# The first context batch of a perceiver layer: loaded ahead, turned between value fills, with the query weights prepared first

## What was changed

In `prepare`, SP loads the first half of x, then Wq in two column halves, then the second half of x, then Wk; Wv gets the second half of `raw` once Wq is split. DVE works on the first four row tiles and both halves of Wq before it touches the second half of x, and PE issues the first three query products before it turns tile 4. The splits of Wk and Wv move between the query products, and all four stores of them (2 MiB each) go on ACT's queue, at products 3, 6, 8 and 11. Eight context tiles are loaded by SP ahead of the fourth `q_split` store, into the room that the rows of x leave. The block ends without a wait for its stores.

In `cross_attention`, SP waits for the weight stores and loads the first value weights, then waits for the query stores and loads the other eight tiles, without staging (all 16 have a place in the room of the keys). PE turns four tiles into the banks of the scores, and then alternates: one value fill, two turns.

```
+class FirstContext:
+    def __init__(self, nc, key_space, sem):
+        self.rows = nc.alloc_sbuf_tensor_at("ctx_first", [P, ST, D], F32, offset=key_space)
+        self.landed = [sem("ctx_first0"), sem("ctx_first1"), sem("ctx_first2")]
...
+    def load(self, sp, ctx, u):
+        sp.dma_start(self.rows[:, u, :], ctx[0, P * u:P * u + P, :]).then_inc(self.landed[max(u // 4 - 1, 0)], 16)
+    def wait(self, pe, u):
+        pe.wait_ge(self.landed[max(u // 4 - 1, 0)], 64 if u >= ST // 2 else 128)
 # prepare, SP
+            x_load(0)
+            for c in range(2):
+                sp.dma_start(raw[:, 1, :, 512 * c:512 * c + 512],
+                             wq.rearrange("(t p) h k -> p t (h k)", p=P)[:, :, 512 * c:512 * c + 512]).then_inc(wq_in[c], 16)
+            x_load(1)
...
+            w_load(0, wk)
+            sp.wait_ge(wq_lo, 2)
+            w_load(1, wv)
             for n in range(16):
+                if n == 3:
+                    sp.wait_ge(normed, B)
+                    for u in range(ST // 2):
+                        first.load(sp, ctx, u)
                 sp.wait_ge(q_parts, n + 1)
...
-            sp.wait_ge(w_out, 64)
-            for n in range(4):
-                sp.wait_ge(q_out[n], 16 * 4)
 # prepare, DVE
+            statistics(0)
+            deviations(0)
+            normalise(0)
+            normalise(1)
+            weights_lo(0)
+            lo(0)
...
+            weights_lo(1)
             for n in range(16):
+                if n == 0:
+                    statistics(1)
+                if n == 1:
+                    deviations(1)
+                    normalise(4)
+                    normalise(5)
...
+                if n in (4, 6, 8, 9):
+                    other_lo((4, 6, 8, 9).index(n))
 # prepare, ACT
+            def split_out(k, part):
+                act.wait_ge(w_lo if part else w_hi, 2 * k + 2)
+                act.dma_start((wk_split, wv_split)[k][part], w_p[:, k, part, :, :].bitcast(F32)).then_inc(w_out, 16)
...
+                if n in (1, 2):
+                    other_hi(n - 1)
+                if n == 3:
+                    split_out(0, 0)
...
+                if n == 6:
+                    split_out(1, 0)
+                if n == 8:
+                    split_out(0, 1)
+                if n == 11:
+                    split_out(1, 1)
 # cross_attention, the order of the first pieces; SP
+    def first_turn(u):
+        return u if u < 4 else u + u // 2 - 1
+    def first_fill(m):
+        return min(4 + 3 * m, ST + m)
+            sp.wait_ge(first.w_out, 64)
+            wv_load(sp, 0)
+            for n in range(4):
+                sp.wait_ge(first.q_out[n], 16 * 4)
+            for u in range(ST // 2, ST):
+                ctx_load(sp, 0, u)
 # cross_attention, ACT
+            act.wait_ge(first.w_out, 64)
+            for no, turn, n in FIRST_ORDER:
```

More of the change, by code:

```diff
@@ L77, in fill_no @@
         return m if last else m + 2 * min(max(m - FIRST_CTX + 1, 0), ST // 2)
+    def first_turn(u):
+        return u if u < 4 else u + u // 2 - 1
+    def first_fill(m):
+        return min(4 + 3 * m, ST + m)
+    FIRST_ORDER = sorted([(first_turn(u), True, u) for u in range(ST)] + [(first_fill(m), False, m) for m in range(16)])
     def ctx_no(u):
@@ L269, in ctx_fill, with first_ctx_fill, first_vk_fill @@
                 last.then_inc(filled, 1)
+            def first_ctx_fill(u):
+                first.wait(pe, u)
+                if u >= 4:
+                    pe.wait_ge(fill_lo, first_turn(u - 4) + 1)
+                for t in range(DT):
+                    last = nc.tensor.transpose(pS[:, 512 * (u % 4) + P * t:512 * (u % 4) + P * t + P],
+                                               first.rows[:, u, P * t:P * t + P], ident[:, :])
+                last.then_inc(filled, 1)
+            def first_vk_fill(m):
+                i, j = m // 4, m % 4
+                if m == 0:
+                    pe.wait_ge(wv_in, 32)
+                if j == 0 and i >= 2:
+                    pe.wait_ge(wk_in[i - 2], 32)
+                if i < 2:
+                    pe.wait_ge(fill_lo, max(first_turn(2 * m + 1), first_fill(m - 2) if m >= 2 else 0) + 1)
+                    v_fill(0, j, i)
+                else:
+                    pe.wait_ge(fill_lo, first_fill(m - 2) + 1)
+                    k_fill(i - 2, j)
             def edge_fill(b, u):
-                pe.wait_ge(ctx_in[u % NS], 16 * (ST // NS * (b + 1) + u // NS + 1))
+                pe.wait_ge(ctx_in[u % NS], 16 * (ST // NS * b + u // NS + 1))
                 pe.wait_ge(exped, 64 * b + 4 * (FIRST_CTX // 4 + 1) + u + 1)
@@ L318, in score @@
                     pe.wait_ge(fill_lo, PRO + PER * b + ctx_no(3) + 1)
-                if h or not first[0]:
+                if h or not fresh[0]:
                     pe.wait_ge(exped, 64 * b + 4 * h)
@@ L353, in weigh @@
                 last.then_inc(weighed, 1)
-            first = [True]
+            fresh = [True]
             def batch(b, last):
@@ L390, in batch @@
                 weigh(b, XH - 1, 3)
[L392 to L402, removed]
+            for _, turn, n in FIRST_ORDER:
+                if turn:
+                    first_ctx_fill(n)
+                    continue
+                if n == 14:
                     score(0, 0)
-                    first[0] = False
-                bank[0] = m % 2
-                fill(ST + m - 1, 0, m // 4, m % 4)
+                    fresh[0] = False
+                bank[0] = n % 2
+                first_vk_fill(n)
             for b in range(batches - 1):
@@ L412, in _, with first_hi_ctx @@
         def _(act):
+            def first_hi_ctx(u):
+                act.wait_ge(filled, first_turn(u) + 1)
+                nc.scalar.copy(ctx_hi[:, :, P * u:P * u + P],
+                               pS[:, 512 * (u % 4):512 * (u % 4) + 512].rearrange("p (t s) -> p t s", t=DT)).then_inc(fill_hi, 1)
             def fill_hi_ctx(no, bk_, u):
@@ L486, in _ @@
             act.sem_inc(o_copied, 1)
[L487 to L492, removed]
+            act.wait_ge(first.w_out, 64)
+            for no, turn, n in FIRST_ORDER:
+                if turn:
+                    first_hi_ctx(n)
+                    continue
+                if n == 8:
+                    act.wait_ge(bias_in, 32)
+                fill_hi_vk(no, n % 2, 0, n // 4, n % 4)
+                if n == 14:
                     for c in range(NCH):
@@ L583, in _ @@
             dve.sem_inc(scale_out, 16)
[L584 to L588, removed]
+            for no, turn, n in FIRST_ORDER:
+                if turn:
+                    first_lo_ctx(n)
+                    continue
+                if n == 8:
+                    dve.wait_ge(bias_in, 32)
+                if n == 14:
                     maxima(0, 0)
-                fill_lo_vk(ST + m, m % 2, 0, m // 4, m % 4)
+                fill_lo_vk(no, n % 2, 0, n // 4, n % 4)
             for b in range(batches - 1):
@@ L610, in norm_steps, with prepare @@
     step(nc.vector.bn_aggr(mv[:, t, :], stats[:, t, :]))
-def prepare(nc, x, wq, bq, wk, wv, ident, wk_split, wv_split, q_split, used):
+class FirstContext:
+    def __init__(self, nc, key_space, sem):
+        self.rows = nc.alloc_sbuf_tensor_at("ctx_first", [P, ST, D], F32, offset=key_space)
+        self.landed = [sem("ctx_first0"), sem("ctx_first1"), sem("ctx_first2")]
+        self.w_out = sem("p_w_out")
+        self.q_out = [sem(f"p_q_out{n}") for n in range(4)]
+    def load(self, sp, ctx, u):
+        sp.dma_start(self.rows[:, u, :], ctx[0, P * u:P * u + P, :]).then_inc(self.landed[max(u // 4 - 1, 0)], 16)
+    def wait(self, pe, u):
+        pe.wait_ge(self.landed[max(u // 4 - 1, 0)], 64 if u >= ST // 2 else 128)
+def prepare(nc, x, ctx, wq, bq, wk, wv, ident, wk_split, wv_split, q_split, shared, key_space, first, used):
     es = ExitStack()
@@ L639, in prepare @@
         x_in = [sem("p_x_in0"), sem("p_x_in1")]
-        wq_in, bq_in = sem("p_wq_in"), sem("p_bq_in")
+        wq_in, bq_in = [sem("p_wq_in0"), sem("p_wq_in1")], sem("p_bq_in")
         w_in = [sem("p_w_in0"), sem("p_w_in1")]
-        w_out = sem("p_w_out")
-        q_out = [sem(f"p_q_out{n}") for n in range(4)]
+        w_out, q_out = first.w_out, first.q_out
         made = sem("p_made")
@@ L659, in _, with x_load, w_load @@
         def _(sp):
-            for hf in range(2):
+            def x_load(hf):
                 sp.dma_start(xs[:, 4 * hf:4 * hf + 4, :], x[4 * hf:4 * hf + 4].rearrange("b p d -> p b d")).then_inc(x_in[hf], 16)
+            def w_load(k, w):
+                sp.dma_start(raw[:, k, :, :], w.rearrange("(t p) h k -> p t (h k)", p=P)).then_inc(w_in[k], 16)
+            x_load(0)
[3 more added lines that the diff above has]
+            x_load(1)
             with nc.allow_non_contiguous_dma(reason="the bias, once"):
                 sp.dma_start(bq_sb[:, :], bq.rearrange("(a u) k -> (u k) a", u=2)).then_inc(bq_in, 16)
[L664 to L669, removed]
+            w_load(0, wk)
```

(14 more changed lines are left out.)

96 lines of the change are left out of this document (49 added, 47 removed).

## The program it belongs to

```
def _L0_xattn_ref(query, value, key, Wq, bq, Wk, bk, Wv, bv, Wo, bo):
    q = jnp.einsum('btd,dhk->bthk', query, Wq) + bq
    k = jnp.einsum('bsd,dhk->bshk', key, Wk) + bk
    v = jnp.einsum('bsd,dhk->bshk', value, Wv) + bv
    q = q * (1.0 / np.sqrt(DK)).astype(np.float32)
    scores = jnp.einsum('bshk,bthk->bhts', k, q)
    probs = jax.nn.softmax(scores, axis=-1)
    attn = jnp.einsum('bhts,bshk->bthk', probs, v)
    return jnp.einsum('bthk,hkd->btd', attn, Wo) + bo

x = x + _L0_xattn_ref(_layernorm(x), ctx_1024, ctx_1024, ...)
x = x + _L0_attn_ref(_layernorm(x), ...)
x = x + _L0_ffn_ref(_layernorm(x), ...)
```

## Baseline

| | us |
|---|---|
| median of three runs (3231.70 to 3231.97) | 3231.82 |
| the profiled execution | 3231.4 |
| its span in the trace | 3229.5 |

### Its profile

The page is one execution under the profiler, slowest core; times in us unless marked ns, Lnnn a source line. Parts: engine busy times, 40 slices in busy tenths (PEclk is TensorE's granted clock), DMA queues, the critical chain, the costliest instruction groups (busy, mean ns, idle before and its releaser), DMA issues. The chain is left out here.

```text
span 3229.5 us, 61890 instructions
## 1 busy us (share of the span) xinstructions
PE 3064.3 (95%) x25870; PEld 2681.9 (83%) x25870; DVE 1686.7 (52%) x2791; ACT 1444.4 (45%) x2978; POOL 115.9 (4%) x88
## 2 busy tenths in 40 slices
PE   6899999999999999999999999999989789989997
PEld 5688888888888888888888888888746689979997
DVE  5355655665565556556556655655533765540001
ACT  3355555555555555555555555555532420012111
POOL 0000000000000000000000000000040320100001
PEclk9799999999999999999999999999989855589998
DMA  7311221121122112112111211211260000218661
GB/s 312 106 56 39 76 65 43 43 79 52 39 76 65 46 54 80 40 38 90 51 45 56 78 39 52 76 46 43 59 159 1 17 34 0 78 54 309 248 226 61
DMA packets 234635, 252.87 MB, mean 78 GB/s; under 512 B 22301, under 2 KB 169917, under 8 KB 233908
## 3 DMA queue, kind: packets, MB, share of 16 engines
q1 hardware_dynamic: 232852, 241.46, 23.5%
q0 software_dynamic: 1280, 4.20, 0.4%
q10 hardware_dynamic: 288, 4.19, 0.3%
HBM read 215.09 MB, written 34.70 MB: 77 GB/s over the span
## 5 line engine op out<-in xcount | busy, mean ns | idle before, releaser
L285 PE MATMUL fills<-wv_group,ctxT_hi 128*128 128x256 f32 x4096 | 776.4, 285 | 0.6 <-DVE ctxT_lo L503 0.6
L293 PE MATMUL fills<-ctxT_hi,wk_pairs 128*128 128x512 f32 x2048 | 702.6, 404 | 0.6 <-DVE keys L524 0.6
L285 PEld LDWEIGHTS fills<-wv_group,ctxT_hi 128*128 128x128 f32 x4096 | 644.0, 189 | 21.8 <-issue 18.2
L524 DVE SCALAR_TENSOR_TENSOR keys<-fills,bk,keys 64x512 fp32r<-64x512 f32 x512 | 383.9, 750 | 392.2 <-ACT keys L432 388.5
L285 PE MATMUL fills<-wv_group,ctxT_lo 128*128 128x256 f32 x2048 | 571.6, 279 | 0.0
L432 ACT ACTIVATE keys<-fills,bk 64x512 fp32r<-64x512 f32 x512 | 349.8, 683 | 399.3 <-PE fills L293 396.0
L293 PEld LDWEIGHTS fills<-ctxT_hi,wk_pairs 128*128 128x128 f32 x2048 | 384.9, 188 | 100.7 <-issue 23.8
L293 PE MATMUL fills<-ctxT_lo,wk_pairs 128*128 128x512 f32 x1024 | 400.4, 391 | 0.0
L517 DVE TENSOR_TENSOR values<-fills,values 128x512 fp32r<-128x512 f32 x256 | 176.7, 690 | 401.9 <-ACT values L427 401.9
L285 PEld LDWEIGHTS fills<-wv_group,ctxT_lo 128*128 128x128 f32 x2048 | 386.5, 189 | 0.0
L561 DVE TENSOR_TENSOR probsT<-probsT_ps,probsT 128x512 fp32r<-128x512 f32 x504 | 348.5, 692 | 68.9 <-ACT probsT L464 59.9
(11 more groups left out here) (219 smaller groups left out, 3017.7 us busy)
## 6 DMA issues: line engine op xcount, KB each, us to landing
e_w<-in_L_ffn_W SPq DMA_DIRECT2D x64, 1024.0 KB, 8.8
ctx_stage<-in_ctx SPq DMA_DIRECT2D x128, 256.0 KB, 3.0
wv_group<-wv_split SPq DMA_DIRECT2D x64, 512.0 KB, 4.5
wk_pairs<-wk_split SPq DMA_DIRECT2D x128, 256.0 KB, 3.3
q<-q_split SPq DMA_DIRECT2D x256, 64.0 KB, 2.7
q_split<-p_qb SPq DMA_DIRECT2D x16, 512.0 KB, 3.9
o_parts<-o_half SPq DMA_DIRECT2D x128, 64.0 KB, 1.6
a_ua<-o_parts SPq DMA_DIRECT2D x32, 256.0 KB, 5.3
```

Of the source, the lines that this page charges most:

```text
L285: last = nc.tensor.matmul(pJ[:, bank[0], 256 * k:256 * k + 256], c[:, t, s:s + P], wv[:, w, t, :], start=t + n == 0, stop=t == DT - 1 and ...
L293: last = nc.tensor.matmul(pJ[:, bank[0], :], wk[:, p, w, t, :], c[:, t, 512 * j:512 * j + 512], start=t + n == 0, stop=t == DT - 1 and n == 2)
L524: last = nc.vector.scalar_tensor_tensor(out=keys[lo_rows(j), x, 512 * j:512 * j + 512], in0=pJ[DK * a:DK * a + DK, bk_, :], scalar=bk_sb[h ...
```

## A guess before measuring

Ahead of the first value fill, DMA transfers and the chain through DVE to the first product bound it. First value fill 86 + value stage 31.1 = 117.1, 17.0 us earlier: 3231.4 to 3214.4, plus 0.4: 3214.8; range 3208 to 3223.

## Measured

New time over old: 0.9936, so faster.

The change took 3208.60 us (four runs, 3206.28 to 3211.30), before 3231.89 beside it: ratio 0.9936, interval 0.9924 to 0.9949, faster by 23.3 us. Two further comparisons of the same kernel gave 0.9944 (0.9930 to 0.9957) and 0.9948 (0.9935 to 0.9962). The forecast was a gain of 17.0 us and a time of 3214.8.

What follows compares the result with a forecast made beforehand.

Steps and rivals of the forecast that it cites:

- The path: Whole change: worth the time by which the key fills come earlier, first key fill at 117.1 instead of 134.1 us.
- The start of the products: Preparation: first query product at 19.9 instead of 30.41 us, PE done at about 70; that alone is not the gain.
- The transfers: Preparation: from 34 us DMA moves 49.6 us of bytes, plus 2.4 for start and landing; first value fill at 86.
- No reason for a hole: Transfers of the preparation: DMA has no idle stretch from 34 us on, until the value weights are in.
- The value stage: Cross attention's value fills mixed with 12 turns: 23.9 + 7.2 = 31.1 us, bounds 29.0 and 35.7.
- The rest: Everything from the first key fill on: nothing changes in order or count, and the gain is not given back.
- Rival A: Value stage: fills and turns stay at 1.2 GHz, 53.4 us; key fills at 139.4, total 3237.1; chance 0.05.
- Rival B: Preparation: ACT's stores starve SP's ring, query store 3 lands at 59.2, first value fill 91, total 3219.8; chance 0.14.
- Rival C: No new cost: first value fill at 82, value stage 29.0, key fills at 111.0; gain 23.1, total 3208.7; chance 0.11.

Runs made afterwards that it cites:

- more_bytes: The change with Wk's hi part stored a second time, 2 MiB more to move ahead of the value weights; 3215.62 us, ratio to before 0.9961.
- four_ahead: The change with only context tiles 0 to 3 loaded ahead, tiles 4 to 7 behind the first value weights; 3205.81 us, ratio to before 0.9933.
- old_prep: The change with the preparation's loads, products and stores of before, keeping eight tiles ahead, no end waits and new cross attention; 3212.07 us, ratio to before 0.9947.
- change_beside: The change, unedited, run once more beside four_again on the same chip; 3210.98 us, ratio to before 0.9948.
- four_again: four_ahead, unedited, run once more beside the change on the same chip; 3204.50 us, ratio to before 0.9929.
- ahead_late: The change with the eight tiles ahead placed before query store 10 instead of 3 in SP's ring; 3209.52 us, ratio to before 0.9945.
- eight_first: The change with eight tiles turned ahead of the first value fill, then two after each of four fills; 3206.22 us, ratio to before 0.9935.

## Looking back

### Why the prediction was right

*The path* was right: the change is worth the lead of the first key fill, and that is set by the bytes ahead of the first value weights, then by PE. more_bytes, four_ahead and old_prep show it.

*The start of the products* came at 19.36 (19.9), the last ended at 70.07 (69.68 + 0.39; 70), and that this would not be the gain was right; old_prep goes further: beside the new cross attention the early start adds nothing that shows. The 70 is partly luck: the waits for late tiles, 2.5 in the sum, were 0.23, and the wait for query store 3, not in the sum, cost PE 0.51 + 0.27 + 0.30.

*The transfers*: 84.6 to 85.9 against 86. "No reason for a hole" from 34 on was wrong: there was one of 4 x 0.55 = 2.2 us, from 62 to 66. The sum came out even so because its other terms were too long: 34 + 49.6 + 2.4 = 86 has 52.0 us for moving and landing, and 84.6 - 34 - 2.2 = 48.4 were needed. So the path is shown, and the nearness of the number is in part two errors that offset each other.

*The value stage* was mis-sized: 29.7 against 31.1 (29.9 and 28.8 in the other two profiles), since a turn between fills costs (29.7 - 23.9) / 12 = 0.48, not 0.60. These two sizes, 1.4 us each, make the 19.8 out of the 17.0.

*The rest*: of 23.3 us measured, 19.8 are the first key fill's, and about 3.5 lie behind it (3097.3 - 3093.8), where I had none. The fourteen profiles span 4.7 us there, the change's own three 3093.8 to 3095.9, so this is the spread of the runs and no effect of the change that these runs show. Split at SP's first load of `o_parts` for the next block, near the end of the steady part (the other two blocks follow and take over 900 us), neither part shows one. The load in the kernel before and then in the change:

```profile
2325.07 6.16 SPq L49 DMA_DIRECT2D a_ua<-o_parts  x8
```
```profile
2303.51 6.03 SPq L49 DMA_DIRECT2D a_ua<-o_parts  x8
```

From the first key fill to this load it is 2191.0 us before, and 2189.2, 2190.6 and 2192.7 in the change's three profiles; from there to the end 906.3, and 904.6, 904.0 and 903.2, where all fourteen lie between 902.7 and 906.8. One difference looks like a cause, but the other profiles don't bear it out: the kernel before has a short stretch at the lower clock at the first softmax that the change's first profile lacks. Here the window with that softmax in the kernel before, in the change, in change_beside and in four_again:

```profile
160.00:170.00 10.00, 7.49 (x44) 6.22 (x44) 3.70 (x7) 5.21 (x13) 0.00 (x0) 0.83 0.57 172
```
```profile
140.00:150.00 10.00, 7.23 (x54) 6.22 (x55) 4.74 (x8) 5.45 (x13) 0.00 (x0) 1.00 0.57 172
```
```profile
140.00:150.00 10.00, 7.71 (x47) 6.02 (x46) 4.31 (x8) 4.57 (x11) 0.00 (x0) 0.83 0.56 172
```
```profile
140.00:150.00 10.00, 9.17 (x59) 7.72 (x60) 5.62 (x9) 2.15 (x4) 0.00 (x0) 0.83 0.18 60
```

The granted clock is 0.83, 1.00, 0.83 and 0.83: the change has the stretch in another profile, and four_again has it with one of the shortest rests, 3093.1. What decides such stretches stays open. Three comparisons gave 23.3, 19.5 and 16.8 us, 19.9 on average; the forecast's 17.0 lies at their low end, the lead in the trace at 18.3 to 20.7.

*Rival A* is refuted: 1.00 from 90 to 114 us. *Rival B's* wait was there almost as worked out, not its price: it had DVE wait until query store 3 lands at 59.2, and DVE went on at 58.45; the last weight store went out late, at 65.11 (57.72 in four_ahead), and behind it the transfers were full again. The hole was 2.2 us; ahead_late, and four_ahead beyond its 3.4, put the price at 0.8 to 2.7 us. *Rival C's* 23.1 was met in the first comparison, but not by its path: the first value fill was never at 82, and the first key fill at 113.4 at the earliest, not 111.0. Its reason came in one profile of three: in change_beside the clock rose after the first four turns (the last section has the windows), and the value stage, which was at the lower level only from 85 to 88 us, took 28.8, under C's 29.0.

### What to carry to other kernels

Where transfers are full up to a point, count the bytes ahead of the transfer that the next stage waits for: here starting the compute earlier was worth nothing beside the other half of the change, and loading ahead more than the first step needs costs its own bytes (with four tiles ahead in place of eight the key fills came 4.4 us earlier in the traces). Two edits that remove the same idle time of DMA don't add. And a difference of a few us behind the changed stretch is to be held against the same stretch of several profiles before it gets a cause.

### What the runs showed of the hardware

Turns alone can be followed by the full clock. In eight_first 32 transposes in a row, after 9.1 us without work on PE, ran at 0.50 for 6 us, and the level was 1.00 at 85 us, before the first fill. With 16 in a row it differed from profile to profile of the same kernel: in the change's first profile the level stayed at 0.50 until 90 us, while in change_beside it rose after the turns, as PE waited for the value weights, and was down again once the fill ran:

```profile
81.00:82.00 1.00, 0.00 (x0) 0.00 (x0) 0.84 (x2) 0.57 (x1) 0.00 (x0) 0.78 1.05 335
82.00:83.00 1.00, 0.00 (x0) 0.00 (x0) 0.29 (x1) 0.00 (x0) 0.00 (x0) 1.00 1.06 354
85.00:86.00 1.00, 1.00 (x6) 1.00 (x6) 0.00 (x0) 0.00 (x0) 0.00 (x0) 0.50 1.02 371
```

In the kernel before, 64 with a wait after every two tiles stayed at 0.50 for 23.5 us; the second and the fourth pair there:

```profile
89.50 1.94 PE L267 MATMUL fills<-ident,ctx_stage 128*128 128x128 f32 x8 [0.78 <-DVE ctxT_lo L503]
97.25 1.97 PE L267 MATMUL fills<-ident,ctx_stage 128*128 128x128 f32 x8 [3.22 <-DMA ctx_stage<-in_ctx]
```

That the waits made the difference is not shown by a run. The Trainium skill, "TensorE: Matmul & The Clock Gate", Part 4: PE-mode transpose, says that the full clock does not engage for transposes; for these float32 ones eight_first shows that it can.
